# A seventh batch routed in the first part of a two-layer transformer kernel

## The chip, the core and the metric

The kernel runs on one core of one Trainium2 chip. Its metric is the device time of one launch in microseconds (us). The engines are named as in the profile: TensorE (PE, with its weight loads PEld), VectorE (DVE), ScalarE (ACT), GpSimd (POOL) and SyncE (SP, which here only issues DMAs).

## What is computed

The reference takes x of 8 batches of 512 tokens with 256 channels, in float32, through four sublayers, each of the form

```
x = x + layernorm(f(layernorm(x)))
```

In order, f is: local window attention with a latent branch, a feed-forward with ternary weights, an RWKV-6 layer (a scan over the tokens of a batch), and a mixture of 16 experts. The last of them is what the change is about. For each token it computes

```
scores = sigmoid(x @ gate_w.T)
idx    = top 4 of (scores + gate_b)
w      = 2.5 * scores[idx] / sum(scores[idx])
y      = sum over the 4 experts of w * (silu(x @ w1_e) * (x @ w3_e)) @ w2_e
y      = y + (silu(x @ w1_s) * (x @ w3_s)) @ w2_s          # the shared expert, for every token
```

Only the four chosen experts of a token are computed by the kernel: the normalized rows are sorted by expert in HBM and multiplied expert by expert in tiles of 128 rows.

## The kernel before

The program has two parts, one block of instruction streams each, with a barrier between them at the exit of the first block (line 159 in the profile): every engine first finishes what it has (its drain), and then all go on together.

**The first part** (`mid_token_layers`) runs attention and feed-forward of batch b beside the RWKV layer of batch b - 1. The order on each engine is written out by hand as a string of letters: `weave` (line 99) takes the next step of the attention stream for an "a" and the next step of the RWKV stream for an "r". Batch 0 and the loop over batches 1 to 7 use `ORDER`. After the loop one RWKV batch is left, number 7, and there `ORDER_END` (line 91) weaves it with `expert_rows` instead of attention: the first batches, whose x is complete, get their routing and shared expert. Each batch has eight steps (line 78):

```
("stat", "norm", "turn", "low_x", "route", "hidden", "place", "down")
```

That is: statistics of the layer norm; normalization; transposes on TensorE and copies of them on ScalarE; routing matmuls on TensorE and the low parts of x on VectorE; gate/up products on TensorE and the choice of experts on VectorE; the hidden product, and on TensorE the counting of rows; the destination of each row on VectorE; the down product. An engine that has nothing in a step passes over it. `STEPS_ROWS` has (`EARLY` + 1) times these eight names: the batches numbered 0 to `EARLY` - 1, and one more round in which only POOL has work. POOL works one round behind: in round b it computes the root for the normalization of batch b (line 889) and then sends the rows of batch b - 1 to their places in HBM, two scattering DMAs ("puts", line 882) in each of the eight steps, 16 a batch, one for each of 4 tiles of 128 tokens and 4 choices.

The last steps of the RWKV batch stand in `STEPS_TAIL` (line 79): `o_tok`, `o_var`, `wait0` to `wait5` (in the first three of them VectorE has its Newton steps), `o_norm` (line 714, on VectorE), `o_back` (on TensorE eight repeated matmuls that only keep it busy, line 1102, then transposes; on ScalarE the affine step; on VectorE line 719), `o_out` (the output product on TensorE, line 1122; statistics on VectorE, lines 470 to 475; the root on POOL, line 821) and `rresid` (normalization and residual on VectorE). SyncE then stores the batch (line 364). Its own queue holds, in this order, the loads of the x of the early batches (line 374: batch b + 2 is loaded when batch b is normalized), the stores of their shared expert's output (line 378), and last the store of batch 7.

With `EARLY` = 6, the last round of the string, in which only POOL works, lies between the steps `wait2` and `rresid` of the RWKV tail on every engine; the steps of one round there are

```
wait2 stat6 wait3 norm6 wait4 turn6 wait5 low_x6 o_norm route6 o_back hidden6 o_out place6 rresid down6
```

**The second part** (`expert_layer`) does the same eight things for the remaining batches (`LATE` = 8 - `EARLY`, line 1526) and gets the weights ready. 17 sets of weights (the shared expert and 16 experts) are loaded by SyncE into a ring of four buffers (lines 1648 to 1652), and split into a high part on ScalarE (line 1979) and a low part on VectorE (line 1738); a buffer is loaded again when its low part is made. The shared expert's set comes first, and `weights_of(b)` (line 1609) shares the other 16 out over the late batches: they are split at the end of the work of each. SyncE waits until x of all batches is stored and the puts of the early batches have landed before it loads weights (lines 1654 to 1657). Behind the last set VectorE and TensorE make the lists of tiles, SyncE and ScalarE fill up the end of each expert's rows (line 1665), and the expert loop begins: 144 tiles of 128 rows in groups of 8, loaded by line 1673 and line 1684. In the loop SyncE also loads back x of the early batches, one in each group up to group `EARLY` (line 1676), and the first `n_ahead` of the shared outputs (line 1680); the others follow after the loop (line 1694). `n_ahead` is 3 with `EARLY` = 6 (line 1585: the free tiles less 3). At last the four expert rows of each token are summed, normalized and added to x.

Of the kernel before, what the change touches and what calls it, by code (L numbers as in the profile page):

```python
# [38 lines left out]
LEAD = 4  # L39
W13, W2 = NK * 2 * INTER, D  # L40
WE = W13 + W2
EARLY = 6
W_RING = 4
X_AHEAD = 3
H_BEHIND = 2
# [23 lines left out]
for n in range(N_LOC + 2):  # L69
    if n > NT and n % NT == 1:  # L70
# [6 lines left out]
              + [f"scan{n}" for n in range(N_SCAN + 2)])  # L77
STEPS_ROWS = [name for _ in range(EARLY + 1) for name in ("stat", "norm", "turn", "low_x", "route", "hidden", "place", "down")]
STEPS_TAIL = ["o_tok", "o_var", "wait0", "wait1", "wait2", "wait3", "wait4", "wait5", "o_norm", "o_back", "o_out", "rresid"]
# [4 lines left out]
    tensor="aaarrarrrrrrararrarrraararraararrarrarararrraararararrraarrarararrraararaaraaarrrrrraarrrrraaaaarraaaaraaraaaaa",  # L84
    vector="ararrrarrarrraararrrrraarraarararrarararraarrarararrarraarrararraarraraarrarararaarrrrarraararraaaaraaraaaaaraa",
    scalar="aarrrrrraarrarrraraaarrraraararrrrarrrrrararrraarraaraaraaarrrraaarraaaaaraarararrarrarrrarrrraaaarraaaaaaarraa",
    gpsimd="arrrrrarrarrrarrrrrraraarrarararrrarrrarraararrarraaraaaaraaaraarrraaararraraaaaaarraaraaaarraarrrrarraraararaa",
# [1 line left out]


ORDER_END = dict(
    tensor="rrrrrrrrarrrrraraararararaararararaararararaarararaararararaararararaararararaararararaararararararararararararara",
    vector="rrrrrrrrarrrrraraararararaararararaararararaarararaararararaararararaararararaararararaararararararararararararara",
    gpsimd="rrrrrrrrarrrrraraararararaararararaararararaarararaararararaararararaararararaararararaararararararararararararara",
    scalar="rrrrrrrrarrrrraraararararaararararaararararaarararaararararaararararaararararaararararaararararararararararararara",
)


# [59 lines left out]
def mid_token_layers(nc, t, x3, x_rows, y_shared, before, rows_out, y_stored, x_stored):  # L158
    with ExitStack() as ctx:
# [135 lines left out]
        def after(name, n):  # L295

            return B * PER[name] + n
# [26 lines left out]
        def _(sp):  # L324
# [65 lines left out]
            sp.dma_start(e_w_raw[:, W13:], t["w2e"][NE]).then_inc(late_loaded, 16)  # L390
            for b in range(EARLY):
                if b + 2 < EARLY:
                    sp.wait_ge(sem["normed"], after("normed", b + 1))
# [6 lines left out]
        def _(ve):  # L400
# [329 lines left out]
            def expert_rows():  # L730
# [9 lines left out]
                V.tensor_scalar(e_tri, e_tri, 0.0, None, ALU.max).then_inc(e_const, 1)  # L740
                for b in range(EARLY):

# [71 lines left out]
        def _(gp):  # L814
# [60 lines left out]
            def expert_rows():  # L875
# [8 lines left out]

                for b in range(EARLY + 1):
                    for n, name in enumerate(STEPS_ROWS[:8]):
                        if n == 0 and b < EARLY:
                            gp.wait_ge(sem["var"], after("var", b + 1))
# [1430 lines left out]
```

## Time and profile before

| | us |
|---|---|
| median of 3 runs | 2201.29 |
| lowest and highest | 2200.94, 2201.91 |
| the profiled execution | 2210.3 |
| its span, first to last instruction | 2208.5 |
| TensorE matmul busy | 1818.8 (82%) |
| VectorE busy | 1532.1 (69%) |
| ScalarE busy | 863.3 (39%) |
| POOL busy | 709.7 (32%) |

The busy shares are means over stages with different limits. The loop over the batches ends near 1575 us, the last RWKV batch with the early rows takes the time to the barrier at 1825.2 us, the late batches and the lists that to 1908 us, the expert loop that to about 2130 us, and the rest are the sums at the end. A time of the profile is counted from the start of the span. One execution with the profile on takes 9 us more than the median without, so that differences are taken between profiles or between times, never across.

### The profile page before, as it was taken

How to read it: one execution, taken by the hardware profiler on the slowest of the kernel's cores; microseconds unless marked ns; L12 is line 12 of the kernel's file. 1: busy time of each engine (PE TensorE's matmuls, PEld its weight loads, DVE VectorE, ACT ScalarE, POOL GpSimd, SP SyncE). 2: the span in 40 equal slices, each digit the busy share in tenths (PEclk: the TensorE clock that was granted, in tenths of full speed). 3: DMA queues.
4: the chain of work that ended last, by engine and by line, in shares of the span. 5: the costliest groups of instructions: out<-in, count | busy, mean ns of one | idle time of the engine just before them, and what ended most of it. 6: DMA issues, size and time to landing. Idle time of an engine off the chain costs nothing. (4 is left out here: it accounts for less than half of the span.)

```text
span 2208.5 us, 32795 instructions
## 1 busy us (share of the span) xinstructions
PE 1818.8 (82%) x10766; PEld 1165.7 (53%) x10766; DVE 1532.1 (69%) x3312; ACT 863.3 (39%) x1846; POOL 709.7 (32%) x643
## 2 busy tenths in 40 slices
PE   4878998898899889889988988998675654499977
PEld 2544555454555545545554555554444433489953
DVE  2346696598669668866965896697589845577736
ACT  1343353343335334433533343343422213366733
POOL 0000241043014104411420340143048863467641
PEclk9589999999999999999999999999876666699989
DMA  4000000000000000000000000000113234676667
GB/s 142 1 1 10 1 2 10 11 1 1 21 1 1 11 11 1 1 20 1 1 10 11 1 1 20 1 1 1 39 50 113 83 117 159 215 231 196 191 208 267
DMA packets 83443, 119.49 MB, mean 54 GB/s; under 512 B 12665, under 2 KB 70077, under 8 KB 83136
## 3 DMA queue, kind: packets, MB, share of 16 engines
q1 hardware_dynamic: 67088, 79.43, 11.4%
q0 software_dynamic: 13056, 35.68, 4.3%
q8 instruction: 105, 1.72, 0.3%
q10 hardware_dynamic: 3120, 2.06, 0.3%
q14 instruction: 74, 0.61, 0.1%
HBM read 67.43 MB, written 51.79 MB: 54 GB/s over the span
## 5 line engine op out<-in xcount | busy, mean ns | idle before, releaser
L681 DVE TENSOR_TENSOR_SCAN s_buf<-r_work,kvb 128x512 f32<-128x512 f32 x256 | 361.8, 1416 | 0.0
L866 POOL TENSOR_TENSOR p_buf<-s_buf,r_work 128x512 f32<-128x512 f32 x128 | 152.3, 1190 | 457.2 <-DVE s_buf L681 447.9
L956 ACT ACTIVATE probs<-bank_s,nmx 128x256 f32<-128x256 f32 (+1 forms) x512 | 186.9, 452 | 92.1 <-DVE nmx L541 90.5
L866 POOL TENSOR_TENSOR r_work<-s_buf,r_work 128x512 f32<-128x512 f32 x128 | 158.2, 1238 | 172.3 <-DVE s_buf L681 172.0
L821 POOL TENSOR_TENSOR rstd<-vare,mhalf 128x4 f32<-128x4 f32 x48 | 48.4, 1008 | 496.5 <-DVE vare L475 496.5
L974 ACT ACTIVATE pt<-bank_s 128x1024 f32<-128x1024 f32 (+1 forms) x128 | 117.6, 918 | 230.1 <-PE bank_s L1260 230.1
L670 DVE TENSOR_TENSOR kvb<-r_work,bank 128x512 f32<-128x512 f32 x256 | 174.2, 681 | 15.7 <-PE bank L1383 6.9
L1958 POOL DMA_INDIRECT y_rows<-w_in_ys,m_y_idx x144 | 141.9, 985 | 89.0 <-ACT w_in_ys L2046 52.2
L541 DVE TENSOR_REDUCE nmx<-bank_s 128x4 f32<-128x1024 f32 (+1 forms) x128 | 137.6, 1075 | 40.1 <-PE bank_s L1210 39.3
L1382 PE MATMUL bank<-v_hi,sel_v 128*128 128x512 f32 x256 | 130.2, 508 | 21.8 <-DVE kvb L670 15.4
L1210 PE MATMUL bank_s<-kT,qT 32*128 32x256 f32 (+1 forms) x1024 | 139.1, 391 | 0.0
L1260 PE MATMUL bank_s<-ident,probs 128*128 128x128 f32 x896 | 135.7, 290 | 2.0 <-ACT probs L956 1.3
L1102 PE MATMUL bank_s<-wmask,ident_b 128*128 128x512 bf16 x308 | 87.7, 436 | 52.6 <-DVE vare L475 49.6
L1102 PE MATMUL bank<-wmask,ident_b 128*128 128x512 bf16 x352 | 101.2, 439 | 34.0 <-DVE vare L475 33.3
L1115 PE MATMUL bank<-r_work,wrk 128*128 128x512 f32 x256 | 120.8, 616 | 7.1 <-DVE r_work L643 3.4
L1260 PEld LDWEIGHTS bank_s<-ident,probs 128*128 128x128 f32 x896 | 99.3, 145 | 45.9 <-issue 23.8
L882 POOL DMA_INDIRECT x_rows<-work,kT x96 | 107.6, 1121 | 27.8 <-issue 24.8
L1210 PEld LDWEIGHTS bank_s<-kT,qT 32*128 32x128 f32 x1024 | 86.7, 194 | 56.3 <-issue 50.8
L1382 PEld LDWEIGHTS bank<-v_hi,sel_v 128*128 128x128 f32 x256 | 51.6, 202 | 107.3 <-DVE kvb L670 52.3
L1383 PE MATMUL bank<-v_lo,sel_v 128*128 128x512 f32 x256 | 108.0, 422 | 0.0
L617 DVE TENSOR_TENSOR g_lo<-work,g_hi 128x512 fp32r<-128x512 f32 x64 | 44.3, 693 | 66.6 <-ACT g_hi L1002 57.6
L1102 PEld LDWEIGHTS bank<-wmask,ident_b 128*128 128x128 bf16 x352 | 36.3, 109 | 95.4 <-DVE vare L475 39.1
(405 smaller groups left out, 4189.5 us busy)
## 6 DMA issues: line engine op xcount, KB each, us to landing
m_xs<-x_rows SPq DMA_DIRECT2D x144, 144.0 KB
w_lo<-y_rows SPq DMA_DIRECT2D x4, 2048.0 KB, 22.6
w_hi<-y_rows SPq DMA_DIRECT2D x4, 2048.0 KB, 24.9
w_in_ys<-in_w SPq DMA_DIRECT2D x17, 256.0 KB, 3.9
x_new<-in_x SPq DMA_DIRECT2D x8, 512.0 KB, 3.8
x_after_rwkv<-x_b SPq DMA_DIRECT2D x8, 512.0 KB, 3.7
m_x_all<-x_after_rwkv SPq DMA_DIRECT2D x8, 512.0 KB, 4.5
out<-m_x_all SPq DMA_DIRECT2D x8, 512.0 KB, 3.5
```

The source lines that it names most:

```text
L541: V.tensor_reduce(nmx[:, n, :].rearrange("p (x h) -> p x h", x=2), score_banks[n % 2][:, :, 0:2 * w].rearrange("p x (h k) -> p x h k", h=2 ...
L670: V.tensor_tensor(kvb[:, n % 2, :], kf[:, n // HD, :], RB[n % 2][:], ALU.mult).then_inc(sem["kv"], 1)
L681: V.tensor_tensor_scan(s_buf[:, n % 2, 1:S + 1], dec[:, n // HD, :], kvb[:, n % 2, :], 0.0, ALU.mult, ALU.add).then_inc(sem["state"], 1)
L866: G.tensor_tensor(p_slot(n), s_buf[:, n % 2, 0:S], rf[:, n // HD, :], ALU.mult).then_inc(sem["rs"], 1)
L956: ins = A(probs[:, n % 2, x, h * w:h * w + w], score_banks[n % 2][:, x, h * w:h * w + w], ACT.Exp, bias=nmx[:, n, 2 * x + h:2 * x + h + 1])
L974: A(pt[:, n % 2, :, 0:w], score_banks[n % 2][:, :, 0:w], ACT.Copy).then_inc(sem["p_sb"], 1)
L1102: T.matmul(dst[:], ident_b[:], wmask[:].rearrange("p a m -> p (a m)"), start=True, stop=True)
L1115: ins = T.matmul(dst, w[:, k, :], src[:, k, :], start=k == 0, stop=k == NK - 1)
L1210: ins = T.matmul(o[:, x, par * w:par * w + w], qT[r:r + 32, g, i * P:(i + 1) * P], kT[r:r + 32, g, par, k0:k0 + w], start=False, stop=True ...
L1260: ins = T.transpose(score_banks[n % 2][:, x, c * P:(c + 1) * P], probs[:, n % 2, x, c * P:(c + 1) * P], ident[:])
L1382: T.matmul(RB[n % 2][:], sel_v[:, j, :], v_hi[:, g, :], start=True, stop=False)
L1958: G.indirect_dma_start(y_rows, bass.IndirectOffsetOnAxis(y_idx[:, y:y + 1], 0), ys[:, s % Y_RING, :], None, bounds_check=B * S * TOPK - 1, ...
```

## The change

`EARLY` goes from 6 to 7, and each string of `ORDER_END` gets eight letters "a" at its end. As the first 114 letters are the same, the seventh batch (number 6) takes the eight steps that stood last in the order before, `stat6` to `down6` above, on all engines, and POOL's puts of that batch are the eight steps behind them, after the last step of the RWKV batch. `LATE` becomes 1; the second part then works on batch 7 alone, `weights_of(0)` is all 16 sets, its x is loaded behind the six small constant loads (line 1643) and no longer ahead of them, and `n_ahead` becomes 4.

```diff
-EARLY = 6
+EARLY = 7
...
 ORDER_END = dict(
-    tensor="rrrrrrrrarrrrraraararararaararararaararararaarararaararararaararararaararararaararararaararararararararararararara",
...
+    tensor="rrrrrrrrarrrrraraararararaararararaararararaarararaararararaararararaararararaararararaarararararararararararararaaaaaaaaa",
...
 )
```

The strings for VectorE, POOL and ScalarE are the same as that for TensorE, before and after.

## Rows read from the trace of the kernel before

**Rows 1.** The page: its first line.

```profile
span 2208.5 us, 32795 instructions
```

**Rows 2.** Line 159, exit of the first part: ns min/median/max, first and last start.

```profile
L159 POOLq DRAIN  x1: 14288/14288/14288, 1810.7 to 1810.7; - x1
...
L159 SPq EVENT_SEMAPHORE  x1: 17/17/17, 1825.2 to 1825.2; - x1
```

**Rows 3.** Timeline of POOL: start us, us, engine, line, operation, count, idle before.

```profile
1769.36 1.06 POOL L882 DMA_INDIRECT x_rows<-work,kT  x1 [0.20 <-issue]
...
1788.71 0.96 POOL L882 DMA_INDIRECT x_rows<-work,kT  x1 [0.30 <-issue]
...
1792.41 0.96 POOL L882 DMA_INDIRECT x_rows<-work,kT  x1 [2.74 <-DVE kT L803]
...
1810.73 1.04 POOL L821 TENSOR_TENSOR rstd<-vare,mhalf 128x4 f32<-128x4 f32 x1 [2.71 <-DVE vare L475]
...
1816.11 0.96 POOL L882 DMA_INDIRECT x_rows<-work,kT  x1 [0.30 <-issue]
```

**Rows 4.** Stretches: length; PE, PEld, DVE, ACT, POOL busy; PEclk; DMA share; GB/s.

```profile
1820.00:1825.00 5.00, 0.00 (x0) 0.00 (x0) 0.00 (x0) 0.00 (x0) 0.00 (x0) 0.50 0.00 0
...
1860.00:1866.00 6.00, 0.00 (x0) 0.00 (x0) 3.89 (x5) 4.04 (x7) 4.78 (x5) 0.58 1.01 341
...
1940.00:1948.00 8.00, 5.29 (x46) 5.07 (x44) 5.07 (x20) 4.04 (x16) 5.35 (x6) 1.00 1.01 318
...
1980.00:1988.00 8.00, 7.15 (x63) 6.95 (x61) 5.85 (x23) 5.11 (x19) 4.67 (x6) 1.00 0.66 197
```

**Rows 5.** Timeline of SyncE's queue, 1690 to 1910 us.

```profile
1815.00 0.38 SPq L366 DMA_DIRECT2D x_after_rwkv<-x_b  x1
...
1825.23 0.38 SPq L1633 DMA_DIRECT2D m_x_all<-x_after_rwkv  x1
...
1855.69 0.37 SPq L1651 DMA_DIRECT2D w_in_ys<-in_w  x1
...
1908.05 1.96 SPq L1673 DMA_DIRECT2D m_xs<-x_rows  x4
```

**Rows 6.** Timeline of VectorE, 1690 to 1910 us.

```profile
1700.28 1.37 DVE L745 BATCH_NORM_STATS2 st<-work 128x6 f32<-128x256 f32 x4
...
1794.23 1.29 DVE L714 TENSOR_TENSOR r_work<-bank,r_small 128x512 f32<-128x512 f32 x2
...
1810.48 0.17 DVE L475 TENSOR_SCALAR vare<-mv 128x4 f32<-128x4 f32 x1
...
1848.34 1.40 DVE L1715 BATCH_NORM_STATS2 m_st<-m_x_all 128x6 f32<-128x256 f32 x4
...
1854.72 3.55 DVE L1738 TENSOR_TENSOR w_lo<-w_in_ys,w_hi 128x768 fp32r<-128x768 f32 x4
...
1864.02 1.88 DVE L1738 TENSOR_TENSOR w_lo<-w_in_ys,w_hi 128x768 fp32r<-128x768 f32 x2 [1.11 <-ACT w_hi L1979]
...
1888.96 0.96 DVE L1738 TENSOR_TENSOR w_lo<-w_in_ys,w_hi 128x768 fp32r<-128x768 f32 x1 [0.44 <-ACT w_hi L1979]
```

**Rows 7.** Timeline of TensorE, 1690 to 1910 us.

```profile
1708.46 3.59 PE L1446 MATMUL bank<-wout,xT 128*128 128x16 f32 x16 [1.72 <-ACT xT L1071]
...
1796.31 3.47 PE L1102 MATMUL bank<-wmask,ident_b 128*128 128x512 bf16 x8
...
1870.31 0.77 PE L2103 MATMUL mbank<-m_xh,w_hi 128*128 128x512 f32 x1
...
1875.12 0.33 PE L2092 MATMUL mbank<-before,m_ones 128*128 128x64 f32 x2
```

**Rows 8.** POOL's put instructions of line 882, one group by mean, one by extremes.

```profile
L882 POOL DMA_INDIRECT x_rows<-work,kT x71 | 79.5, 1119 | 21.7 <-issue 18.6 <-DVE kT L803 2.7 <-PE bank L1398 0.3
...
L882 POOL DMA_INDIRECT x_rows<-work,kT x96: 956/962/1832, 1639.7 to 1816.1; - x96
```

More of the change, by code:

```diff
@@ L91 @@
 ORDER_END = dict(
-    tensor="rrrrrrrrarrrrraraararararaararararaararararaarararaararararaararararaararararaararararaararararararararararararara",
-    vector="rrrrrrrrarrrrraraararararaararararaararararaarararaararararaararararaararararaararararaararararararararararararara",
-    gpsimd="rrrrrrrrarrrrraraararararaararararaararararaarararaararararaararararaararararaararararaararararararararararararara",
-    scalar="rrrrrrrrarrrrraraararararaararararaararararaarararaararararaararararaararararaararararaararararararararararararara",
+    tensor="rrrrrrrrarrrrraraararararaararararaararararaarararaararararaararararaararararaararararaarararararararararararararaaaaaaaaa",
+    vector="rrrrrrrrarrrrraraararararaararararaararararaarararaararararaararararaararararaararararaarararararararararararararaaaaaaaaa",
+    gpsimd="rrrrrrrrarrrrraraararararaararararaararararaarararaararararaararararaararararaararararaarararararararararararararaaaaaaaaa",
+    scalar="rrrrrrrrarrrrraraararararaararararaararararaarararaararararaararararaararararaararararaarararararararararararararaaaaaaaaa",
 )
```

## The prediction

> **What bounds the kernel now.** I began with the page: 2208.5 us of span [rows 1] and a profiled run of 2210.3, against a median of 2201.29 without a profile. All the change does lies in one stretch, from the end of the last RWKV batch to the first row of the expert loop, so I read that stretch engine by engine. First comes the exit of the first part (line 159). POOL's drain starts at 1810.7 and lasts 14.288 us; SyncE's semaphore event, the barrier, comes at 1825.2 [rows 2]. Nothing of the second part is issued earlier, so **POOL sets the barrier**. Its timeline shows why: after the root of the last RWKV normalization (1810.73) it still has four puts to issue, the last from 1816.11 to 1817.07 [rows 3]. The barrier opens 8.1 us later. That tail isn't data: from 1820 to 1825 no engine works and the DMA rate is 0 [rows 4]. Nor is it a backlog of puts: the root at 1810.73 stands behind a dozen of them and is done in 1.04 us.
>
> The second part begins at 1825.23 and issues the first rows for the expert loop at 1908.05 [rows 5]: 82.8 us for two late batches, 17 weight sets and the lists. There the chain runs through the weights: the last set is split at 1889.92 [rows 6], and 18.1 us of lists, filler rows and their landing follow. In the split 1860 to 1866 the DMA engines are full (share 1.01, 341 GB/s) while TensorE has nothing [rows 4].
>
> **The change, part by part.** Before 1794.2 nothing moves: on every engine the new order is the old one with eight letters more behind it. The seventh batch (number 6) takes the steps that were empty on TensorE, VectorE and ScalarE. Its own x load is issued by SyncE once batch 4 is normalized, some 50 us before it is used, and costs nothing.
>
> *Chain into the root.* VectorE finishes the Newton steps and starts the RWKV normalization at 1794.23 [rows 6]. Now the statistics of batch 6 come first there, and its normalization and two subtractions stand ahead of the RWKV multiplication; on TensorE its transposes, routing matmuls and twelve gate/up matmuls stand ahead of the eight clock-keeping repeats at 1796.31 [rows 7], behind which the RWKV output waits. An earlier batch shows the length: statistics at 1700.28 [rows 6], routing matmuls at 1708.46 for 3.59 us [rows 7], so 11.8 us; gate/up takes 1870.31 to 1875.12, 4.8 us [rows 7]. From 1794.23 that gives 1810.8 instead of 1796.31: 14.5 us later. The repeats, 3.47 us now, then come behind dense matmuls and may be faster; I take off 1.0. All behind the repeats (transposes, output product, statistics up to 1810.65 [rows 6]) keeps its length. The root is due 13.5 us later, at about 1824.2.
>
> *Puts.* POOL first waits for the statistics of batch 6 (about 1796.4), so the puts of batch 5, begun at 1792.41 [rows 3], start about 1797.6. Twelve of them stand before the root, four behind it, and then the sixteen of batch 6. Their place, VectorE's step between the root and the RWKV residual, is ready about 2 us behind the root, while POOL is busy with the four: no wait. In a quiet run sixteen puts start from 1769.36 to 1788.71, fifteen intervals of 1.29 us [rows 3]. Sixteen more cost 16 x 1.29 = 20.6 us, all on the path. The tail of 8.1 us stays. Sum: the barrier opens 13.5 + 20.6 = 34.1 us later, at about 1859.3.
>
> *What hides under it.* Batch 6's last steps and its y store now stand before the store of batch 7 in SyncE's queue (issued at 1815.00 now [rows 5]). I put that store at 1815.0 + 13.5 + 2 for the place + 4.5 for the last product and its eviction, 1835: 24 us before the barrier. It costs nothing while POOL covers it; without that cover the barrier would still be about 11 us later.
>
> *What the second part saves.* Of two batches one is left, but all sixteen expert weight sets stay, with a ring of four. Today the first reload is issued at 1855.69 [rows 5], 30.5 us behind the barrier. The second batch's statistics (1.40 us and the reductions behind [rows 6]) and its normalization fall out ahead of it; the x load, now behind six small loads in the queue, gives part back. I take 1.5 us net: 29.0. Then twelve sets of 128 x 768 f32, 4.72 MB [rows 6], and sixteen puts of 128 x 288 f32, 2.36 MB, have to pass at 341 GB/s [rows 4]: 20.8 us, plus 0.96 and 0.9 for the last split and a little start: 52.2. The last split stands at 1889.92 - 1825.2 = 64.7 today. Saving 12.5 us. Bounds: a round of the ring as now, reload at 1855.69 to the split ending 1865.90 [rows 5, 6], is 10.2 us; three rounds give 59.6, so 5.1 saved. At the pace of VectorE alone, 0.96 a set, with 4.5 us until the first lands, 45.0, so 19.7 saved. I take the value from the bytes, as the DMA row is the one in which the same two streams ran.
>
> *The expert loop.* Group 4 loads a y tile besides its x, and group 7 an x. Where x and y came together, TensorE worked 5.29 of 8 us; with x alone, 7.15 of 8 [rows 4]. So 0 to 3.6 us; half of the y stall, 1.3, is taken. The end sums load three y tiles late, as before: 0.
>
> **Sum:** +34.1 - 12.5 + 1.3 = +22.9 us. The span would be 2231.4, the time 2201.3 + 22.9 = **2224.2**.
>
> *A rule weighed.* The puts' mean over the whole stretch, with VectorE busy nearly all the time, is 1.119 + 21.7/71 = 1.42 us, their median 0.962 and their longest 1.832 [rows 8]. The puts of batch 6 run while VectorE has almost nothing, so I keep 1.29. The Trainium skill, page SBUF — State Buffer, section SBUF: two separate sides, says that a transfer issued from POOL can't get its descriptors written while VectorE holds a shared port, and a section further gives about 620 ns alone and 3100 ns overlapped; an estimate by that page for twenty puts beside VectorE is 50 us more, 2274. The trace shows lengthening, but no put beyond 1.832.
>
> **The rivals.**
> 1. *POOL alone is the bound.* If the root doesn't come late (gate/up of batch 6 slips behind the RWKV output in effect, or TensorE runs at 2.4 GHz throughout), POOL issues 32 puts and one root from 1797.6: 32 x 1.29 + 1.2 = 42.5, 1840.1 instead of 1817.07, +23.0. With -12.5 and +1.3: +11.8, **2213**. Against it: TensorE is in order, and the row of routing matmuls alone is 3.59 us.
> 2. *The weights don't get faster.* Three rounds at 10.2 us save only 5.1: +34.1 - 5.1 + 1.3 = +30.3, **2232**. For it: the ring is filled anew each time; against it: the first round contains a cold start.
> 3. *Puts held up by VectorE.* Twenty puts (four and sixteen) as long as the longest, 1.832 + 0.30 against 1.29: +16.8 more, **2241**. It is the mechanism of the page named above. Against it: VectorE then has one residual and two short steps.
> 4. *The other side: faster.* The barrier follows SyncE's store, not POOL. Then it moves by 11 us only, and with the largest saving, 19.7, the result is -9, **2192**. It decides from the point at which the twenty puts behind the root take less than about 9 us, 0.45 each; the shortest put of all 96 takes 0.956 [rows 8]. With the middle saving of 12.5 this case is within noise.
>
> **How the numbers follow.** Forecast 0.70; rival 1 0.10; rival 2 0.11; rival 3 0.03; rival 4 0.03 with the large saving, 0.03 with the middle one. A measurement of this kernel can tell about 0.2% (4.4 us) from no change. Slower: 0.70 + 0.10 + 0.11 + 0.03 = 0.94; same 0.03; faster 0.03. The forecast's own range, from the bounds of saving and loop and +-2 us in the chain, is 2215 to 2233. The range given takes in rivals 1 and 2: 2212 to 2235.
>
> **What would show it.** In the profile after: the root of line 821 near 1824 (rival 1: near 1814); twenty puts in a row behind it; the end of POOL's drain at line 159, and with it the barrier, near 1859; from barrier to the first expert rows about 70 us instead of 82.8 (rival 2: near 78); TensorE's gaps in the expert loop up by about 1 us. The prediction is wrong if the barrier opens before POOL's last put is issued, if puts of batch 6 run beside other steps ahead of the root, or if the second part shrinks by more than 20 us.

## The result, and the profile after

The changed kernel takes 2230.01 us (median of 6, 2214.98 to 2240.29) against 2203.89 us of the kernel before beside it: a ratio of 1.0117 with a 95% interval of 1.0076 to 1.0158, that is 26 us slower, 17 to 35. The forecast was 2224.2 us, 22.9 us slower. The interval also holds rival 2 (30.3 us slower), so that the time alone does not tell the two apart; the pieces of the profile do.

The profiled execution of after took 2240.29 us, the longest of the six; its span is 2238.4 us. Against the span of before [rows 1] that is 29.9 us, in four pieces: the barrier +37.8, from the barrier to the first expert rows -12.0, the expert loop +3.8, the end +0.3. Of the first piece, 3.0 us lie ahead of everything that the change touches: the destinations of batch 5 are ready at 1795.07 instead of 1792.08 us. So 26.9 us belong to the change. In what follows, times in the first part are counted from that point (the memset of line 803 that ends the place step of batch 5), since it drifts from execution to execution. The memset on VectorE before:

```profile
1792.08 0.06 DVE L803 MEMSET kT<- 128x1 f32 x1
```

and after, for batch 5 and for batch 6, whose destinations are ready 34.3 us later:

```profile
1795.07 0.06 DVE L803 MEMSET kT<- 128x1 f32 x1
...
1829.37 0.06 DVE L803 MEMSET kT<- 128x1 f32 x1
```

The exit of the first part in after (line 159: ns min/median/max, first and last start), which answers to [rows 2]:

```profile
L159 POOLq DRAIN  x1: 24378/24378/24378, 1838.4 to 1838.4; - x1
L159 SPq EVENT_SEMAPHORE  x1: 17/17/17, 1863.0 to 1863.0; - x1
```

The timeline of POOL in after, which answers to [rows 3] (start, us, engine, line, operation, idle before it):

```profile
1799.32 1.04 POOL L889 TENSOR_TENSOR rstd<-vare,mhalf 128x4 f32<-128x4 f32 x1 [5.95 <-DVE vare L750]
1800.56 1.16 POOL L882 DMA_INDIRECT x_rows<-work,kT  x1 [0.20 <-issue]
...
1826.45 1.04 POOL L821 TENSOR_TENSOR rstd<-vare,mhalf 128x4 f32<-128x4 f32 x1 [10.67 <-DVE vare L475]
1827.69 1.04 POOL L882 DMA_INDIRECT x_rows<-work,kT  x1 [0.20 <-issue]
...
1831.56 1.78 POOL L882 DMA_INDIRECT x_rows<-work,kT  x1 [0.30 <-issue]
...
1852.62 0.96 POOL L882 DMA_INDIRECT x_rows<-work,kT  x1 [0.30 <-issue]
```

The root of line 821 has moved to 1826.45, and behind it twenty puts stand in a row to 1853.58: 25.89 us, 1.31 from start to start (24.93 us over nineteen intervals). The barrier opens 9.4 us after the last one. What holds the root is on TensorE. Its timeline in after shows batch 6 ahead of the RWKV output, which answers to [rows 7]:

```profile
1801.86 1.97 PE L1440 MATMUL bank_s<-ident,work 128*128 128x128 f32 x8 [2.37 <-DVE work L756]
1805.13 3.59 PE L1446 MATMUL bank<-wout,xT 128*128 128x16 f32 x16 [1.30 <-ACT xT L1071]
1808.56 0.77 PE L1456 MATMUL bank_s<-hiT,w1t 128*128 128x512 f32 x1
...
1813.53 1.67 PE L1102 MATMUL bank<-wmask,ident_b 128*128 128x512 bf16 x7
1815.04 1.04 PE L1423 MATMUL bank<-ident,r_work 128*128 128x128 f32 x8
...
1818.87 5.41 PE L1122 MATMUL bank<-wrk,r_work 128*128 128x256 f32 x16 [1.73 <-DVE r_work L719]
```

And SyncE's queue, which answers to [rows 5]: the store of batch 7 is issued 25.9 us ahead of the barrier, the first reload of the ring 29.4 us behind it, the first expert rows 70.8 us behind it.

```profile
1837.15 0.51 SPq L366 DMA_DIRECT2D x_after_rwkv<-x_b  x1
1863.04 0.34 SPq L1637 DMA_DIRECT2D m_ident<-in_c_ident  x1
1865.84 0.43 SPq L1633 DMA_DIRECT2D m_x_all<-x_after_rwkv  x1
...
1892.42 0.37 SPq L1651 DMA_DIRECT2D w_in_ys<-in_w  x1
...
1933.85 4.06 SPq L1673 DMA_DIRECT2D m_xs<-x_rows  x8
```

### The profile page after: what moved, and what is told of

Read it like the earlier page. It is cut to its first block and busy times, and to the rows that moved or that the text cites. A ratio compares the mean times of both kernels' runs of the same rounds, so it can differ in the third digit from the quotient of the medians.

```text
span 2238.4 us, 32706 instructions
## 1 busy us (share of the span) xinstructions
PE 1815.6 (81%) x10670; PEld 1166.3 (52%) x10766; DVE 1527.1 (68%) x3312; ACT 863.9 (39%) x1846; POOL 705.8 (32%) x643
## 3 DMA queue, kind: packets, MB, share of 16 engines
q1 hardware_dynamic: 68672, 81.01, 11.4%
## 5 line engine op out<-in xcount | busy, mean ns | idle before, releaser
L681 DVE TENSOR_TENSOR_SCAN s_buf<-r_work,kvb 128x512 f32<-128x512 f32 x256 | 357.0, 1397 | 0.0
L882 POOL DMA_INDIRECT x_rows<-work,kT x112 | 122.3, 1092 | 30.1 <-issue 30.1
L1102 PEld LDWEIGHTS bank_s<-wmask,ident_b 128*128 128x128 bf16 x308 | 31.6, 110 | 103.0 <-issue 46.7
```

The lines of the kernel that those rows point to most:

```text
L681: V.tensor_tensor_scan(s_buf[:, n % 2, 1:S + 1], dec[:, n // HD, :], kvb[:, n % 2, :], 0.0, ALU.mult, ALU.add).then_inc(sem["state"], 1)
L882: G.indirect_dma_start(x_rows, bass.IndirectOffsetOnAxis(e_slot[:, b % 2, i, k:k + 1], 0), e_xr[b % 2][:, i, :], None).then_inc(rows_out[b ...
L1102: T.matmul(dst[:], ident_b[:], wmask[:].rearrange("p a m -> p (a m)"), start=True, stop=True)
```

## The experiments

The theory: POOL's last put plus a tail sets the barrier, and the price of the seventh batch is its own chain (statistics to destinations), sixteen puts of 1.29 us, and an expert loop in which one more y tile joins an x; the saving is 12 us of weights and one late batch. The chief rivals: the puts are not on the path, the late root is the price by itself, or the loop's loss is of another kind. The table has the pieces of every run's profile in us: "first part" is from the destinations of batch 5 to the barrier, "second" from there to the first load of line 1673, "loop" from there to the first load of line 1686, "end" the rest of the span; the last two columns are the difference of the median times, against the kernel before on the same chip, and the 95% interval of the ratio. The ratio and the medians do not always say the same (e3: 24.4 us by the medians, 31 by the ratio of 1.0142; e9: 9.6 and 6.2), so that a time here is worth no more than its interval.

| kernel | first part | second | loop | end | time | interval |
|---|---|---|---|---|---|---|
| before | 33.1 | 82.8 | 223.7 | 76.7 | | |
| after | 67.9 | 70.8 | 227.5 | 77.0 | +26.1 | 1.0076 to 1.0158 |
| e1 after again | 68.5 | 70.8 | 228.4 | 77.0 | +29.5 | 1.0114 to 1.0165 |
| e2 before, 16 puts more | 53.4 | 83.4 | 222.7 | 76.0 | +26.4 | 1.0070 to 1.0148 |
| e3 after, batch 6 behind the tail | 71.1 | 70.0 | 224.1 | 76.6 | +24.4 | 1.0103 to 1.0182 |
| e4 before, four puts ahead | 30.2 | 82.3 | 221.4 | 76.2 | -2.2 | 0.9969 to 1.0017 |
| e5 after, four puts ahead | 64.1 | 71.9 | 221.3 | 76.4 | +21.6 | 1.0071 to 1.0146 |
| e6 after, three y ahead | 68.0 | 71.2 | 220.7 | 77.2 | +20.9 | 1.0050 to 1.0119 |
| e7 after, three edits | 64.2 | 68.5 | 220.0 | 77.2 | +13.0 | 1.0022 to 1.0107 |
| e8 before, five batches | (-24.0) | 101.9 | 222.4 | 76.6 | -5.0 | 0.9944 to 1.0026 |
| e9 before, y later | 34.7 | 83.8 | 215.4 | 76.2 | -9.6 | 0.9943 to 1.0001 |
| e10 before, y later, puts ahead | 30.2 | 83.2 | 219.7 | 76.7 | -7.3 | 0.9951 to 1.0000 |
| e11 five batches, y later | (-24.6) | 100.4 | 217.9 | 76.6 | -7.9 | 0.9947 to 0.9989 |
| e12 after, all mended | 64.2 | 68.3 | 218.7 | 76.1 | +13.6 | 1.0032 to 1.0079 |

With five batches there is no place step of batch 5; the numbers in brackets are the barrier against the kernel before, both counted from the destinations of batch 4 (line 803: 1760.13 us before, 1751.16 and 1759.05 in e8 and e11).

**e1, the changed kernel again** (no edit).

> The changed kernel once more, as the measure for the other runs of this group. From its first profile: root of line 821 at 1826.5 us, last put of line 882 ending at 1853.6, barrier at 1863.0, first expert rows 70.8 us behind it, expert loop 227.5 us. If the 3 us by which the Newton steps ended later than in the kernel before (1797.2 against 1794.2) are scatter, this profile has them between 1794 and 1798; if the change causes them, again at 1797. If the loop's 3.8 us more come from the y tile that joins the x of group 4, they are there again (226 to 229); if from the clock of that one execution, the loop is back at 224 to 225.

The pieces came back within 0.9 us, at a place in the program that is 12.9 us earlier (destinations of batch 5 at 1782.21). So the 3 us of drift ahead of the change are scatter. The loop is long again.

**e2, sixteen puts more in the kernel before.**

```diff
+            for i in range(NT):
+                for k in range(TOPK):
+                    G.indirect_dma_start(spare_rows, bass.IndirectOffsetOnAxis(e_slot[:, 1, i, k:k + 1], 0), e_xr[1][:, i, :], None
+                                         ).then_inc(rows_out[1], 16)
...
```

(besides, the spare tensor is declared, and SyncE's two waits for the puts count sixteen more).

> The kernel before, with the sixteen puts of batch 5 sent a second time, to a spare tensor, as POOL's last work in the first part; nothing else moves and nothing waits longer. Theory (POOL's instructions hold the barrier, 1.29 us for each put, tail unchanged): last put ends 20 to 21 us later than 1817.1, barrier 20 to 21 us later than 1825.2, time +20 to +21 us against the kernel before (about 2222). Rival (the barrier follows SyncE's store or the landing of data, and puts are only issued beside it): barrier +0 to +10, time +0 to +10. Rival (puts at the end of the part cost more than 1.29 us each): barrier +24 us or more.

POOL's timeline in e2, around the last put of batch 5 and the sixteen more, and its drain (the line numbers are higher by 1):

```profile
1811.07 0.96 POOL L883 DMA_INDIRECT x_rows<-work,kT  x1 [0.30 <-issue]
1812.33 0.96 POOL L900 DMA_INDIRECT spare_rows<-work,kT  x1 [0.30 <-issue]
...
1831.25 0.96 POOL L900 DMA_INDIRECT spare_rows<-work,kT  x1 [0.30 <-issue]
```

```profile
L160 POOLq DRAIN  x1: 24350/24350/24350, 1817.1 to 1817.1; - x1
L160 SPq EVENT_SEMAPHORE  x1: 17/17/17, 1841.6 to 1841.6; - x1
```

Sixteen puts take 20.2 us here (1812.03 to 1832.21), the barrier moves from 33.1 to 53.4, and nothing else does: the puts are on the path, whole. The time moves by as much, within its interval. The tail behind the last put is 9.4 us as in after, not the 8.1 of before. The rival without a price for puts falls, and by the trace so does that of dearer puts (24 us or more).

**e3, batch 6 behind the RWKV tail** on TensorE, VectorE and ScalarE; POOL's root for it behind the puts of batch 5.

```diff
-    tensor="...rarararararararararaaaaaaaaa",
+    tensor="...rararrrrrrrraaaaaaaaaaaaaaaa",
...
-                        if n == 0 and b < EARLY:
+                        if n == 0 and b < EARLY - 1:
...
+                        if n == 7 and b == EARLY - 1:
+                            gp.wait_ge(sem["var"], after("var", b + 1))
+                            G.tensor_tensor(rstd[:, 0], vare[:, 0], mhalf[:, 0:NT], ALU.pow).then_inc(sem["rstd"], 1)
```

> The changed kernel, but on TensorE, VectorE and ScalarE all eight steps of batch 6 stand behind the last RWKV steps, and POOL's root for the normalization of batch 6 stands behind the puts of batch 5. So the chain into the root of line 821 is that of the kernel before again, and only the sixteen puts of batch 6 with what they wait for stay behind it. Root back at 1811 to 1814 us instead of 1826.5. Theory (what counts is when POOL's last put is issued, and the destinations of batch 6 need root + normalization + routing first in any order): destinations at about 1834, puts to about 1855, barrier at 1861 to 1867, time within 4 us of the changed kernel. Rival (the late root costs its 13 us by itself, on top of the puts): barrier near 1850, time 13 us below the changed kernel.

```profile
1792.12 1.04 POOL L821 TENSOR_TENSOR rstd<-vare,mhalf 128x4 f32<-128x4 f32 x1
...
1798.51 1.04 POOL L896 TENSOR_TENSOR rstd<-vare,mhalf 128x4 f32<-128x4 f32 x1
1816.09 1.23 POOL L882 DMA_INDIRECT x_rows<-work,kT  x1 [16.53 <-DVE kT L803]
...
1835.33 0.96 POOL L882 DMA_INDIRECT x_rows<-work,kT  x1 [0.30 <-issue]
```

The root is back at 17.5 us behind the destinations of batch 5 (18.7 before, 31.4 in after), and yet the barrier is at 71.1, 3 us later than in after. The late root is not the price by itself. POOL now idles 16.53 us for the destinations of batch 6, the sixteen puts follow, and the sum is nearly the same.

**e4, the four last puts of before ahead of the root.**

```diff
-    gpsimd="...rararararararararara",
+    gpsimd="...rarararararararaaarr",
```

> The kernel before, with POOL's last four puts moved ahead of the root of line 821, so that the root is POOL's last instruction in the first part. The root then comes about 2.6 us later (twelve puts fill POOL up to it now, four more take 5.2, and POOL waited 2.7 for its input). Theory A (the drain's tail of 8.1 us hangs on the last put): last put ends about 1812, barrier about 1821 or when the store of batch 7 is done, 3 to 5 us earlier than 1825.2; time -3 to -5 us. Theory B (the tail follows POOL's last instruction of any kind): barrier about 1822.4, time -2 to -3 us. Theory C (SyncE's store is as late): barrier 1825 or later, time 0 to +2 us.

```profile
1806.57 1.04 POOL L821 TENSOR_TENSOR rstd<-vare,mhalf 128x4 f32<-128x4 f32 x1
```

The first part is 30.2 us instead of 33.1: theory B, the tail hangs on POOL's last instruction of any kind (root ends at 1807.61, barrier at 1815.7, again 8.1). The gain is seen in the trace; in the times, 2.2 us less with an interval from 0.9969 to 1.0017, it is not.

**e5, the same four puts of after ahead of the root.**

```diff
-    gpsimd="...rarararararararararaaaaaaaaa",
+    gpsimd="...rarararararararaaarraaaaaaaa",
```

> The changed kernel with POOL's last four puts of batch 5 moved ahead of the root of line 821, into the 11 us in which POOL waits for that root's input. Theory (what sets the barrier is the destinations of batch 6, then sixteen puts and the tail): the root keeps its place; the puts of batch 6 begin when VectorE has their destinations (1829.4 in the first profile, 1817.2 in the second) and not behind the four puts (1832.8 and 1820.5, the start of the fourth); barrier 3.5 to 4.2 us earlier, counted from the destinations of batch 5: 64 to 65 us behind them instead of 68.0 and 68.5; time -3 to -5 us. Rival (the chain into the root alone, the four puts run beside something): barrier unchanged, time 0.

```profile
1807.45 0.96 POOL L882 DMA_INDIRECT x_rows<-work,kT  x1 [0.30 <-issue]
1813.95 1.04 POOL L821 TENSOR_TENSOR rstd<-vare,mhalf 128x4 f32<-128x4 f32 x1 [5.53 <-DVE vare L475]
1817.22 1.04 POOL L882 DMA_INDIRECT x_rows<-work,kT  x1 [2.23 <-DVE kT L803]
...
1836.32 0.96 POOL L882 DMA_INDIRECT x_rows<-work,kT  x1 [0.30 <-issue]
```

The four puts fit into POOL's idle time. The root stays where it was (31.4), the puts of batch 6 now wait for their destinations (2.23 us), and the first part is 64.1 us, 3.8 to 4.4 less, as the theory has it.

**e6, three shared outputs ahead instead of four.**

```diff
-        early_y, n_ahead = slots[:EARLY], len(slots) - 3
+        early_y, n_ahead = slots[:EARLY], len(slots) - 4
```

> The changed kernel, but in the expert loop three shared outputs are loaded ahead instead of four, so that group 4 loads an x alone; the fourth is loaded after the loop. Theory (the y tile in group 4 costs the loop its 4 us: in the 12 us of that group TensorE worked 12.0 before and 9.3 to 9.7 after): TensorE is again busy for 11.5 to 12 of those 12 us, and the loop, from the first rows to the first load of the end, takes 221 to 225 us instead of 227.5 and 228.4; the end grows by 0 to 2 us. Time -1 to -4 us. Rival (the loop is longer because it starts later, at another clock or behind other writes): 227 to 229 us as in the changed kernel.

The 12 us of group 4, from 44 us behind the first expert rows, in before, after, e1 and e6 (length; PE, PEld, DVE, ACT, POOL busy; PEclk; DMA share; GB/s):

```profile
1952.05:1964.05 12.00, 12.00 (x106) 12.00 (x105) 9.62 (x39) 8.42 (x33) 8.27 (x9) 1.00 0.69 214
```

```profile
1977.85:1989.85 12.00, 9.69 (x72) 9.49 (x71) 6.99 (x27) 6.28 (x24) 6.89 (x7) 0.87 0.71 228
```

```profile
1965.47:1977.47 12.00, 9.27 (x81) 9.07 (x80) 7.55 (x30) 6.50 (x25) 7.02 (x8) 1.00 0.81 251
```

```profile
1963.07:1975.07 12.00, 12.00 (x106) 12.00 (x106) 9.70 (x39) 8.11 (x32) 8.36 (x9) 1.00 0.76 222
```

Without the y in group 4 TensorE has no gap, with it 2.3 to 2.7 us; what it waits for there in after is one row tile:

```profile
PE mbank L2165 <- DMA m_xs<-x_rows: 2.3, 1, 2.3
```

From the x of group 4 to the next x the four executions with that y (after, e1, e3, e5) took 15.2, 14.0, 14.9 and 12.4 us, and 11.1 without it in before, e2, e4, e6 and e7. So the y costs 1.3 to 4.1 us, 3.0 in the mean. A lower clock is not the cause: after has 0.87 granted there, but e1 has 1.00 and the same gap. The loop of e6 is 220.7; but e5, with the y, has 221.3, so that the whole loop scatters by more than this one tile. Theory and rival are told apart by the group, not by the loop's length.

**e7, all three at once**: the puts of e5, the tile of e6, and the x of batch 7 ahead of the six small loads.

```diff
-            if LATE > 1:
-                load_late_x(0)
+            load_late_x(0)
...
-            if LATE < 3:
-                load_late_x(LATE - 1)
-            else:
-                load_late_x(1)
```

> The changed kernel with the four puts ahead of the root, three shared outputs ahead instead of four, and the x of batch 7 loaded first in the second part instead of behind six small loads. If the three are independent: barrier -3.5 to -4.2, second part -1 to -2.7 (the x load is issued 2.7 us earlier), loop -2.5 to -4; time -7 to -10 against the changed kernel, still 16 to 22 us above the kernel before. If the weights and not the x are the chain of the second part, it stays at 70.0 to 70.9 us and the time is 1 to 2.7 us higher than that. Rival (the seventh batch is a gain once these are mended): within 4 us of the kernel before.

The three are independent: first part 64.2, second part 68.5 (2.4 less than the mean of the five runs with the late x load), loop 220.0. The pieces add to 13 us less than in after and 15 less than in e1, but to 11 less than the means of all profiles of the changed kernel whose piece was not edited, as the loop scatters. It remains 13.0 us slower than before (5 to 24 by the interval), less than the 16 to 22 expected: the rival by which the seventh batch is a gain once mended falls.

**e8, five batches** in the first part of the kernel before.

```diff
-EARLY = 6
+EARLY = 5
...
-    tensor="...arararararararararara",
+    tensor="...arararrrrrrrr",
```

(and the same letters of the other three engines).

> The kernel before with five batches in the first part instead of six, the same change in the other direction: the last eight letters a are dropped, so the last RWKV steps have nothing woven between them and the root of line 821 is POOL's last work. Theory (a batch in the first part costs what of its chain and puts nothing hides, and saves 12 us of the second part): second part 94 to 97 us (82.8 + 12.3), the loop 0 to 4 us shorter as group 3 loads no y; first part: no puts behind the root (-5.3 us) and none before it that hold it up, so the barrier 5 to 15 us earlier; time from -6 to +7 us against the kernel before. Rival (each batch in the first part costs alike, some 27 us net as the seventh): time -20 us or more. Rival (the sixth batch was hidden whole): barrier at most 5 us earlier, time +5 to +8 us.

```profile
1779.12 0.96 POOL L882 DMA_INDIRECT x_rows<-work,kT  x1 [0.30 <-issue]
1784.35 1.04 POOL L821 TENSOR_TENSOR rstd<-vare,mhalf 128x4 f32<-128x4 f32 x1 [4.27 <-DVE vare L475]
```

```profile
L159 POOLq DRAIN  x1: 7713/7713/7713, 1784.3 to 1784.3; - x1
L159 SPq EVENT_SEMAPHORE  x1: 17/17/17, 1792.2 to 1792.2; - x1
```

The time came out inside the range of the theory, -5.0 us and not to be told from no change, but through two misses that cancel: the barrier is 24.0 us earlier (5 to 15 expected), the second part 19 us longer (12 expected). The barrier's number has a reserve: in before the stretch just ahead is of the longer of two modes (last section), and against e2 less its own 20.2 us and 1.3 of tail it would be 18 (59.1 to 41.0, from the destinations of batch 4 at 1760.96). So the sixth batch costs 18 to 24 us and saves 19, about even, where the seventh costs 34 and saves 12. Both rivals fall: the batch was not hidden, and the time is not 20 us less (12 at most by the interval).

**e9, the y tiles of before in groups 7 to 9**, behind the last x.

```diff
-                if g <= n_ahead:
-                    sp.dma_start(y_sh[g - 1], rows(y_shared[g - 1:g])).then_inc(x_in[0], 16)
+                if EARLY < g <= EARLY + n_ahead:
+                    sp.dma_start(y_sh[g - 1 - EARLY], rows(y_shared[g - 1 - EARLY:g - EARLY])).then_inc(x_in[0], 16)
```

> The kernel before, with the three shared outputs that are loaded in groups 1 to 3 of the expert loop loaded in groups 7 to 9 instead, behind the last x. Theory (a y tile costs time because it joins an x and the row tiles of its group: such groups take 12.4 to 15.2 us from x to x, those with an x alone 11.1): groups 2 and 3 now take 11.1 to 11.6 us each instead of 13.4 and 14.1, groups with a y alone cost nothing, the loop takes 216 to 219 us instead of 221.4 to 223.7, time -4 to -6 us. Rival (each y tile costs its bytes wherever it is loaded): groups 2 and 3 faster, groups 7 to 9 slower, loop 221 to 224, time 0.

SyncE's loads of x (line 1676) and y (line 1680) in e9:

```profile
1915.48 0.43 SPq L1676 DMA_DIRECT2D m_x_all<-x_after_rwkv  x1
1926.63 0.47 SPq L1676 DMA_DIRECT2D m_x_all<-x_after_rwkv  x1
1937.82 0.43 SPq L1676 DMA_DIRECT2D m_x_all<-x_after_rwkv  x1
...
1960.40 0.44 SPq L1676 DMA_DIRECT2D m_x_all<-x_after_rwkv  x1
1971.49 0.49 SPq L1680 DMA_DIRECT2D y_sh<-y_shared  x1
1982.91 0.43 SPq L1680 DMA_DIRECT2D m_xf<-y_shared  x1
1993.98 0.49 SPq L1680 DMA_DIRECT2D w_in_ys<-y_shared  x1
```

Groups 2 and 3 take 11.2 us each, and the groups with a y alone 11.4 and 11.1. A tile costs time where it joins another, not by itself; the rival falls. The loop is 215.4, 8.3 us less than in before, but only 4.5 of them lie ahead of the sixth x, where the edit took the y away. Behind it the loop took 153.3 us, and in the nine profiles that load no y there 153.1 to 158.2 (157.1 in before), so that the other 3.8 us are within the scatter. The time is 9.6 us less by the medians and 6.2 by the ratio, the interval just touching 1.

**e10, both gains in before** (the edits of e4 and e9).

> The kernel before with both edits that looked like gains: POOL's last four puts ahead of the root of line 821 (barrier 2.9 us earlier in the trace) and the shared outputs loaded in groups 7 to 9. If they add up: barrier 30.2 us behind the destinations of batch 5 instead of 33.1, loop 216 to 219 us; time -6 to -9 us. Rival (the loads of y cost alike anywhere): -2 to -3 us.

The barrier is at 30.2 as in e4, and the sixth x is issued at the same point as in e9 (61.8 and 62.1 us behind the first rows), but the rest of the loop took 157.9 instead of 153.3 us. Both lie in the range of that stretch without any y in it, so that this profile speaks neither for nor against a sum of the two gains. The times can't tell either (-7.3 against -9.6, each with an interval of 5 to 6 us to either side). What moves the rest of the loop is open.

**e11, five batches with the y later** (the edits of e8 and e9).

> Five batches in the first part, with the two shared outputs that are loaded ahead in groups 6 and 7 instead of 1 and 2. From the trace with five batches: barrier 24 us earlier than before and second part 19 us longer, again; loop 217 to 220 us instead of 222.4 by the theory that only a y that joins an x costs. Time -6 to -9 us against the kernel before; by the rival (y costs alike anywhere) -4 to -6 us.

Barrier and second part as in e8, the loop 4.4 us shorter than in e8. One group with a y alone took 12.2 us here. The ratio is 0.9968 (0.9947 to 0.9989): with e9 and e10 it is one of three versions 7 to 10 us below the kernel before by their medians, 5.5 to 7 by their ratios, and the one whose interval leaves out no change. The three can't be told apart.

**e12, the changed kernel with all that was mended**: e7 with four shared outputs in groups 8 to 11.

> The changed kernel with all that was mended in it: four puts ahead of the root, the x of batch 7 first, and the four shared outputs loaded in groups 8 to 11. Barrier 64 us behind the destinations of batch 5, second part 68.5 us, loop 215 to 218 us (220.0 with three in groups 1 to 3). Time +6 to +11 us against the kernel before, so that the seventh batch stays a loss; by the rival (y costs alike anywhere) +13 us as without the last edit; if the whole loss lay in what was mended, 0 or less.

The pieces are as in e7, the loop 1.3 us shorter; the time is 13.6 us above the kernel before (1.0032 to 1.0079), by the number for the case without a gain from the last edit. The sixth x comes 4.0 us earlier than in e7, and the rest of the loop takes 2.6 us more, again within its scatter.

## Why the prediction was right

By the means of all profiles whose piece was not edited, the change moves the barrier by 34.2 us (33.9 to 68.1), the second part by -12.2 (83.1 to 70.9), the loop by +2.7 (222.6 to 225.3) and the end by +0.4: +25.1. The forecast had +34.1, -12.5, +1.3 and 0.

- **POOL sets the barrier**: shown by e2. Three terms of it: the root came 12.7 us later against the destinations of batch 5 (13.5 forecast); routing took 3.59 us and gate/up 4.9 as the earlier rows had it, and the repeats 1.67 us for the seven recorded instead of 3.47 for eight [rows 7], more than the 1.0 taken off (in after they follow the gate/up matmuls and the granted clock was 1.00 in them, in the kernel before it was 0.54). The puts took 1.31 us each from start to start, 1.29 forecast. The tail did not stay at 8.1 but grew to 9.4; that term was missed, and e2 has it too. The root 0.8 us below its forecast hides part of it in the sum.
- **The reason given for the barrier was too narrow.** I added the delay of the root and the puts behind it. e3 and e5 show that the root is only the marker: what counts is when the destinations of batch 6 are ready (34.3 us behind those of batch 5 in after), then sixteen puts, then the tail, and, in the order of the change, the puts of batch 5 that stand in between (4 us). The sum was the same because in that order the destinations stand right behind the root. Rival 1, by which an early root leaves POOL alone as the bound, would not have come true that way: with the root early, in e3, POOL waits for the destinations.
- **SyncE's store is hidden**: issued at 1837.15, 25.9 us ahead of the barrier; forecast 1835 and 24.
- **The second part**: first reload 29.4 us behind the barrier (29.0 forecast), last split ending at 1916.15, 53.1 behind it (52.2), then 17.7 us of lists and filler rows (18.1 before). From the reload to the last split it is 23.7 us (23.2 forecast), at 298 GB/s in the mean, 351 to 360 from 1900 to 1910 with the DMA engines full, 200 to 290 ahead of that. So the bytes fit as the bound, though no run changes them. Rival 2 falls with that. The x load behind the six small loads gave back 2.4 us, as e7 and e12 show.
- **The loop was the mis-sized term**: half of the y stall was taken, 1.3 us, where TensorE's whole idle time in that row of [rows 4], 8 less 5.29, 2.7 us, was at hand; measured in group 4 it is 3.0, from 1.3 to 4.1.
- **The rule weighed**: in the 25.9 us in which the twenty puts ran, VectorE was busy for 5.2 us with the place step and the RWKV residual, and one put was longer, 1.78 us, while VectorE added the residual (line 726, 1831.28 to 1832.51). The first four, beside the place step and the residual, took 5.95 us together (1827.69 to 1833.64), 0.8 more than four of 1.29, all of it in that one put; rival 3 wanted 16.8 us more over the twenty, and falls. The rule of the Trainium skill, page SBUF — State Buffer, section SBUF: two separate sides, is stated for VectorE operations that hold the shared port; at its 3100 ns the first four would have taken 12.4 us, an estimate by that page, and the measurement decides here. Whether these VectorE operations are of that kind no run shows, and none loads VectorE through all of these puts, so the rule itself stays untested.
- **Rival 4**, the other side, falls with e2: the barrier does follow POOL. Its turning point was misadded: for the barrier to move by 11 us and not by 34.1, the twenty puts, 25.8 us at 1.29, would have to take 2.7, 0.13 each, and not 9 and 0.45. The shortest put of all, 0.956, is far from either.
- **The forecast's own range** was put too tight: its bounds added end to end give 2214 to 2236, not 2215 to 2233. The time lies inside either.

## What to carry to other kernels

Work that is woven into the tail of another stage is free only as far as the cover reaches: each further batch costs the part of its own chain that sticks out, plus whatever one engine must still issue behind it (here sixteen puts, 20.2 us in e2), while the saving elsewhere shrinks. Follow the batch to its last instruction on its slowest queue, and price the exit of the stage from there. And before a loop is blamed for its bandwidth, look which transfers are issued together: in e9 three tiles moved to groups without another load brought the sixth x forward by 4.5 us, and the groups that got them took 11.1 to 11.4 us, where groups with an x alone, the first group aside, took 11.1 to 12.1 in all profiles.

## What the runs showed of the hardware

- The exit of a block waits for POOL about 6.8 us after a lone root (e8, e11), 8.1 us after POOL's last instruction where puts stand close ahead of the last root and at most four behind it (before, e4, e9, e10), and 9.4 us where sixteen or more follow it (after, e1, e2, e3, e5, e6, e7, e12). What makes it grow no run shows. From 1854 to 1862 in after no engine works and 18 GB/s are moved. The drain's row begins 15.2 us, twelve puts, ahead of the end of the last put, and 15.1 us in e2; so the length of that row does not measure the tail.
- Places that no edit touches moved by 20 us from profile to profile (destinations of batch 5 between 1774.65 and 1795.07). Part of it shows as two modes of the same stretch, from the destinations of batch 4 to those of batch 5: 27.2 us in three profiles and 31.4 to 32.1 in nine, at a granted clock of 0.69 and of 0.60 to 0.62 (before, then e1; both rows have the same 82 matmuls):

```profile
1760.13:1792.08 31.95, 18.65 (x82) 15.45 (x82) 19.62 (x70) 8.36 (x13) 23.18 (x22) 0.60 0.31 110
```

```profile
1755.00:1782.21 27.21, 14.04 (x82) 11.42 (x82) 19.44 (x70) 8.36 (x13) 21.15 (x20) 0.69 0.32 113
```

  What decides between the two clocks, the program being the same, no run here shows. The first and the second part, each counted from its own start, were steady within 2 us in kernels that share them; the loop was not (221.3 to 228.4 with the same instructions), nor were whole times; a change of 3 us (e4) can be read from the trace and not from a dozen times. The 9 us by which the profiled execution of the kernel before lies above its median are scatter of this size too, not a price of the profile: the profiled executions of e4 and e9 took 0.6 and 0.5 us more than the medians of their kernels, those of e3 and e5 5.2 and 4.7 less.
